# A fused attention and FP8 feed-forward block: the rounding of activations in three VectorE passes instead of four, with sizes from ScalarE

**Trace summary.** The page is one execution under the profiler, slowest core; times in us unless marked ns, Lnnn a source line. Parts: engine busy times, 40 slices in busy tenths (PEclk is TensorE's granted clock), DMA queues, the critical chain, the costliest instruction groups (busy, mean ns, idle before and its releaser), DMA issues.

```text
span 1129.9 us, 20968 instructions
## 1 busy us (share of the span) xinstructions
PE 951.9 (84%) x7706; PEld 392.6 (35%) x7706; DVE 862.9 (76%) x1450; ACT 657.5 (58%) x1343; POOL 312.8 (28%) x336
## 2 busy tenths in 40 slices
PE   4588788888999989998989999999899899984344
PEld 2233333333333333333434333333334343432222
DVE  7778788887777978787777877787978786437775
ACT  2156566677656666666656666666666665763322
POOL 3011333333101414132323232231414132443212
PEclk9998899999899999999999999999999999996766
DMA  7962422132582221215812121109521110000000
GB/s 149 141 181 65 123 60 81 54 93 57 124 119 59 67 68 30 59 40 122 126 44 68 59 58 40 49 22 168 83 69 30 29 41 10 2 10 10 10 10 19
DMA packets 157230, 74.87 MB, mean 66 GB/s; under 512 B 111096, under 2 KB 142920, under 8 KB 157128
## 3 DMA queue, kind: packets, MB, share of 16 engines
q1 hardware_dynamic: 155240, 67.70, 27.8%
q0 software_dynamic: 1760, 5.77, 1.8%
q10 hardware_dynamic: 128, 0.07, 0.0%
HBM read 43.28 MB, written 4.19 MB: 42 GB/s over the span
## 4 chain that ended last, share of the span: by engine, by line
PE 42%; DVE 39%; issue 11%; ACT 4%; POOL 3%; DVEq 0%; POOLq 0%; ACTq 0%
DVE mch L1063 18%; PE ps L860 13%; PE ps L836 8%; PE ps L881 6%; PE ps L779 5%; PE ps L904 3%; DVE ff L979 2%; DVE ff L975 2%; PE ps L784 2%; DVE ff L983 2%; ACT pr L629 1%; DVE upd L1106 1%; DVE cmb L1096 1%; PE ps L842 1%; DVE ff L1139 1%
## 5 line engine op out<-in xcount | busy, mean ns | idle before, releaser
L629 ACT ACTIVATE pr<-ps 128x512 f32<-128x512 f32 (+4 forms) x832 | 397.1, 530 | 226.3 <-PE ps L842 111.5
L1063 DVE TENSOR_REDUCE mch<-ps 128x2 f32<-128x1024 f32 (+4 forms) x416 | 432.9, 1055 | 62.8 <-PE ps L779 30.5
L860 PE MATMUL ps<-pr,vf 128*33 128x512 f32 (+4 forms) x1664 | 380.5, 537 | 0.0
L836 PE MATMUL ps<-qst,kst 97*64 97x512 f16 (+4 forms) x1600 | 250.3, 370 | 7.2 <-ACT pr L629 4.9
L779 PE MATMUL ps<-kTh,qTh 32*128 32x512 f16 (+4 forms) x832 | 155.3, 371 | 68.1 <-DVE mch L1063 45.7
L779 PEld LDWEIGHTS ps<-kTh,qTh 32*128 32x128 f16 x832 | 39.5, 91 | 282.3 <-DVE mch L1063 112.8
L836 PEld LDWEIGHTS ps<-qst,kst 97*64 97x64 f16 (+1 forms) x1600 | 77.4, 111 | 96.5 <-ACT pr L629 56.7
L860 PEld LDWEIGHTS ps<-pr,vf 128*33 128x33 f32 (+1 forms) x1664 | 86.7, 113 | 56.4 <-issue 4.3
L1139 DVE SCALAR_TENSOR_TENSOR ff<-ps,scs,wsb 128x352 f32<-128x352 f32 x56 | 32.6, 583 | 62.8 <-PE ps L881 62.8
L446 POOL TENSOR_TENSOR t_q<-ff 128x768 bf16<-128x768 f32 (+1 forms) x24 | 40.4, 1682 | 95.2 <-DVE ff L983 95.2
L881 PE MATMUL ps<-wgu,t_T 128*64 128x352 bf16 x768 | 65.2, 312 | 0.0
(11 more groups left out here) (149 smaller groups left out, 1164.2 us busy)
## 6 DMA issues: line engine op xcount, KB each, us to landing
kst<-kTh SPq DMA_DIRECT2D x128, 100.1 KB, 2.2
ksrc<-in_ctx SPq DMA_DIRECT2D x16, 768.0 KB
vf<-in_ctx SPq DMA_DIRECT2D x48, 256.0 KB, 5.5
kst<-kTl SPq DMA_DIRECT2D x64, 100.1 KB, 2.2
xs<-in_x SPq DMA_DIRECT2D x16, 256.0 KB, 4.2
qst<-qTh SPq DMA_DIRECT2D x128, 32.0 KB, 1.9
near<-in_ctx SPq DMA_DIRECT2D x4, 1024.0 KB, 6.9
out<-xs SPq DMA_DIRECT2D x16, 256.0 KB, 2.0
```

The lines of the kernel that those rows point to most:

```text
L629: nc.scalar.activation(pr[0:kn, n % NP, q0:S], ps[0:kn, j, q0:S], ACT.Exp, scale=SCALE).then_inc(ex_done, 1)
L836: last = nc.tensor.matmul(ps[a:e, j, q0:S], kst[s][0:ST, r, k0 + a:k0 + e], qst[s][0:ST, r, q0:S], start=True, stop=(t < DT))
L860: nc.tensor.matmul(ps[64 * j:64 * j + VW, 2 + pp % 2, q0:S], vf[0:kn, t, h, :], pr[0:kn, n % NP, q0:S], start=(t == 0), stop=(t == NT - 1) ...
L1063: nc.vector.tensor_reduce(mch[:, qt, 2 * hp:2 * hp + 2, c], both[:, :, 0:k1 - k0], AX.X, ALU.max).then_inc(dve_free, 1)
```

**Timings so far.**

- profiled execution: 1131.63 us
- its span: 1129.9 us
- TensorE matmul busy: 951.9 us (84%)
- VectorE busy: 862.9 us (76%)
- ScalarE busy: 657.5 us (58%)
- GpSimd busy: 312.8 us (28%)
- chain that ended last: TensorE 42%, VectorE 39%, ScalarE 4%, GpSimd 3% of the span
- its largest line: VectorE row maxima, L1063, 18% of the span

**Task.**

```python
# x (4, 512, 512), ctx (4, 1601, 512); 16 heads of 32; feed-forward width I = 1408
x = x + tanh(g_xattn) * mha(layernorm(x), ctx, ctx)      # causal at the end of ctx, masked bias -10000
h = layernorm(x).reshape(2048, 512)

def reorder_quantize(x, idx):                    # fp8(.) rounds to float8_e4m3
    scale = max(abs(x)) / (448 * 6)
    xr = (x / scale)[:, idx]
    scale_x = max(abs(xr), axis=1) / 448
    return fp8(xr / scale_x), scale_x, scale

# each linear layer rounds its weight rows to fp8 in the same way
t = silu(gate(h)) * up(h)                        # h rounded by rows (512 wide)
x = x + tanh(g_ffn) * down(t)                    # t rounded by rows (1408 wide)
```

**Change tried.** For the rows and the hidden activations the mask pass on VectorE is gone. ScalarE reads the unscaled values once more and writes their scaled absolute value into the buffer `m`, just before it scales the values themselves. VectorE then does the pass that turns `m` into the constant (with other constants, as `m` is now the size and not its power of two), the addition, and the subtraction as before. Two semaphores are new, and the wait for the buffer `m` moves to ScalarE with its first writer. Weights are rounded as before.

```diff
+    MIN_SIZE, SIZE_ROUND = 2.0 ** -6 * (1.0 + 2.0 ** -16), 2.0 ** 20 - 1.0
...
         def scale_rows(act, n):
-            xc, v = rows_of(n)[0:2]
+            xc, v, m = rows_of(n)[0:3]
             act.wait_ge(rscale_ready, n + 1)
+            nc.scalar.activation(m, xc, ACT.Abs, scale=scs[:, n % QT, 2:3]).then_inc(rows_sized, 1)
             nc.scalar.activation(v, xc, ACT.Copy, scale=scs[:, n % QT, 2:3]).then_inc(rows_scaled, 1)
...
         def scale_hidden(act, n, half_of):
-            v = t_v[tile_set(n)][:, H_COLS[half_of]]
+            v, m = t_v[tile_set(n)][:, H_COLS[half_of]], t_m[tile_set(n)][:, H_COLS[half_of]]
             act.wait_ge(hscale_ready, n + 1)
+            if n >= 1 and half_of == 0:
+                act.wait_ge(qt_ready, 2 * (before_in_set(n) + 1))
+            nc.scalar.activation(m, v, ACT.Abs, scale=scs[:, n % QT, 6:7]).then_inc(hidden_sized, 1)
             nc.scalar.activation(v, v, ACT.Copy, scale=scs[:, n % QT, 6:7]).then_inc(hidden_scaled, 1)
...
+        def scale_size(s, m):
+            s.step(nc.vector.tensor_scalar(m, m, MIN_SIZE, SIZE_ROUND, ALU.max, ALU.mult))
+
...
         def rows_round(dve, s, n):
             _, v, m, _, _ = rows_of(n)
+            dve.wait_ge(rows_sized, n + 1)
+            scale_size(s, m)
             dve.wait_ge(rows_scaled, n + 1)
-            take_exponent(s, v, m)
-            make_rounder(s, m)
             add_rounder(s, v, m).then_inc(qx_added, 1)
...
         def hidden_round(dve, s, n, half_of):
             v, m = t_v[tile_set(n)][:, H_COLS[half_of]], t_m[tile_set(n)][:, H_COLS[half_of]]
+            dve.wait_ge(hidden_sized, 2 * n + half_of + 1)
+            scale_size(s, m)
             dve.wait_ge(hidden_scaled, 2 * n + half_of + 1)
-            if n >= 1 and half_of == 0:
-                dve.wait_ge(qt_ready, 2 * (before_in_set(n) + 1))
-            take_exponent(s, v, m)
-            make_rounder(s, m)
             add_rounder(s, v, m).then_inc(qt_added, 1)
```

More of the change, by code:

```diff
@@ L291, in flamingo_gated_block @@
             sem(n) for n in ("hscale_ready", "hidden_scaled", "qt_added", "qt_ready", "qtT_mm", "dn_mm"))
+        rows_sized, hidden_sized = sem("rows_sized"), sem("hidden_sized")
         y_done, out_st = sem("y_done"), [sem(f"out_st{t}") for t in range(QT)]
```

**After the run.** The kernel now needs 1.6% less time.

The kernel after the change takes 1114.12 us, the median of 4 runs (1112.11 to 1116.41), against 1132.2 us before on the same chip: a ratio of 0.9841, 95% interval 0.9821 to 0.9862, or 18.1 us off.

The account below looks back on a forecast made before the run. The prediction took VectorE and TensorE handing work to each other as the bound, with ScalarE partly idle. 8 us from 12 attention tiles and 3 us from four tail tiles, together 11 us, gave 1121 us, range 1112 to 1128 us.

Parts of the forecast that it names:

- VectorE and TensorE hand the work to each other: Steps carrying a tile: chain runs between row maxima on VectorE; ScalarE waits for matmuls, 147.1 us ahead of 512-column exponentials.
- The masks are 1.61 us a tile: Rows and both hidden halves: one VectorE pass over each removed, 0.424 + 0.552 + 0.636 us, 26 us over 16 tiles.
- Exponentials behind an added pass start up to 0.9 us later: Attention steps: in-order ScalarE delays the next step's scores, so only 0.6 to 0.7 us a tile comes back.
- Twelve tiles gain it: Attention steps: 12 tiles at about 0.6 to 0.7 us each give 8 us.
- The tail gives 3 us: Last four tiles: mask stands in the chain, addition waits for ScalarE's second pass; 0.8 us a tile, 3 us.
- The strongest way to the other side: Attention steps: TensorE waits for late exponentials, 12 tiles lose some 0.9 us each, about 1140 us; slower by over 0.2%: 0.06.

**Why the prediction was right in direction and too small in size.**

The prediction was 1121 us, a gain of 11 us, with a range of 1112 to 1128; the kernel took 1114.1 us, a gain of 18.1 us. **The main cause of the gain is that VectorE's mask passes stood in the chain of the attention steps, and that ScalarE did its new passes there in time in which it had been waiting:** with the mask passes alone taken out a usual group of steps went from 59.79 to 58.40 us, with ScalarE's passes alone added it stayed at 59.79 us, and with both it took 58.49 us. A group is here the time from one hand-over of row maxima on VectorE to the next; the ten groups spoken of lie between the sixth and the sixteenth hand-over and hold the hidden rounding of tiles 0 to 9.

- *VectorE and TensorE hand the work to each other through the steps that carry a tile, and ScalarE waits.* Right for the ten groups: of their 601.4 us before, the chain that ended last lies for 259 us on VectorE, 280 us on TensorE and 20 us on ScalarE, none of these in the scaling passes; after the change ScalarE's part is 20 us again, none of it in the new passes.
- *The masks are 1.61 us a tile, 26 us in all.* The passes are that long; with them alone removed 22.4 us came off, 1.39 us for a usual group of steps.
- *Exponentials behind an added pass start up to 0.9 us later, the scores of the next step wait, and only 0.6 to 0.7 us a tile comes back.* This is the step that failed. 1.30 us a tile came back. The exponentials did start late, by 0.82 us behind the first half and 0.46 us behind the second in the kernel with the passes added and the masks kept, but the scores of the next step started within 0.01 us of their old place: TensorE was waiting for VectorE there. One step later the exponentials were on time again, since before the change they had waited 0.98 us for TensorE at that place and 0.67 us at the next. The prediction had named this idle time, 147.1 us ahead of the widest exponentials alone, and still charged nearly 1 us of the 1.61 us of masks for it without reading how much of it stood at the steps in question.
- *Twelve tiles gain it.* Ten groups do, 14.8 us together. Tile 10's hidden activations and later work fall into the last group and the tail, where there are no row maxima left to compute and VectorE is not what the matmuls wait for; at tile 10's down product the lead over the kernel before is 14.5 us, against 15.0 us at tile 9's. At that one tile the charge for late exponentials was right (below).
- *Not foreseen:* one of the ten groups gained 2.9 us, 1.5 us more than a group of the same kind, because a fall of TensorE's clock in it did not come (below).
- *The tail gives 3 us, 0.8 us a tile, as the addition waits for ScalarE's second pass.* The mechanism was right and the size near: 3.8 us from tile 11's down product to the last one. From the reciprocal to the first addition took 2.2 us before, 1.8 us after, and 1.6 us with the masks out and no passes on ScalarE.
- *The strongest way to the other side: 1140 us, if the exponentials behind the added passes are what TensorE waits for.* In the ten groups they are not. Even with the masks kept and the passes added, so with all of ScalarE's price and none of VectorE's gain, ten groups took 601.6 us against 601.4 us. That kernel's 1137.7 us lie 5.4 us over the one before, and the traces put the loss in the tail, 8.6 us there in the profiled execution, the longest of its four.

The step that failed holds where VectorE does not hold TensorE. In the last group there are no row maxima, and the scores behind tile 10's second added pass waited for the exponentials. The same matmuls on TensorE before, and then after the change:

```profile
981.83 0.36 PE L836 MATMUL ps<-qst,kst 97*64 97x449 f16 x2
```

```profile
967.04 0.38 PE L842 MATMUL ps<-qst,kst 97*64 97x449 f16 x2 [0.41 <-ACT pr L631]
```

At the last hand-over of row maxima the lead was 15.4 us; these scores start 14.8 us apart, and tile 10's down product comes with 14.5 us. From that hand-over to this product the three kernels with the added pass at tile 10 took 36.8 us, and the two without it 36.0 and 36.1 us: 0.8 us, close to the 0.9 us by which the prediction had expected exponentials to be late.

The parts add up in the profiled executions: 0.6 us up to the sixth hand-over, 14.8 us in the ten groups from there to the sixteenth (1.5 us of it from the clock), 4.1 us behind it (with the 0.8 us lost at tile 10 taken off), together 19.5 us of span. The medians differ by 18.1 us; the profiled execution after was the fastest of its four.

The new function, the absolute value, brought no further load of tables on ScalarE. These are the only two loads in the trace after, as many as before:

```profile
L696 ACT ACT_TABLE_LOAD x1 | 1.3, 1283 | 9.7 <-PE ps L928 9.7
L671 ACT ACT_TABLE_LOAD x1 | 1.3, 1283 | 0.0
```

The Trainium skill, in "ScalarE: Activation LUTs", section "Table sets: the hidden batching unit", says that cheap functions, the absolute value among them, are in every table set. The trace agrees, with 48 new passes among exponentials and hyperbolic tangents and no further load.

**What to carry to other kernels.**

Before work is moved to an engine with idle time, look in the timeline at the very steps that will carry it: the wait ahead of the next instruction there is what the added pass can use up for nothing, and here 0.98 and 0.67 us swallowed delays of up to 0.82 us that the prediction had charged at nearly 1 us a tile. The wait only helps while the engine that needs the results is held by something else: at the one tile where VectorE did not hold TensorE, 0.8 us was lost after all. Where the same code also runs in a serial stretch, price it there separately: in the tail of the profiled executions the added passes cost 8.6 us with the masks kept, and 1.2 us once VectorE's remaining pass could run beside them, both with some TensorE clock in them. The next limit looks near: TensorE's matmuls are busy for 55.7 of 58.7 us in a group after the change, so further passes taken off VectorE may not come back whole; no run here tests that.

**What the runs showed of the hardware.**

**TensorE's clock fell behind longer waits for VectorE.** In the longest of the ten groups (63.03 us before, 60.12 us after) TensorE before the change was busy 5.60 of 8.70 us behind VectorE, and then ran 4.3 us at a mean granted clock of 0.60, most of it at 1.2 of 2.4 GHz. Windows of TensorE before (us, PE busy, granted clock, DMA share, GB/s):

```profile
565.00:573.70 8.70, 5.60 (x42) 1.00 0.11 14
573.70:578.00 4.30, 4.26 (x30) 0.60 0.00 0
```

and after, in the same steps:

```profile
559.50:568.20 8.70, 6.61 (x46) 1.00 0.41 44
568.20:572.50 4.30, 4.23 (x44) 1.00 0.00 0
```

The kernel with the masks kept and the passes added shows the same fall (0.60 in 4.3 us) and the same 63.03 us; all three kernels with the masks out take 59.92 to 60.12 us there. So in these five traces the fall goes with the masks: with them TensorE waited 1.38 and 1.76 us for VectorE at the two halves; without them it waited 0.86 and 1.30 us after the change, and the clock stayed up, worth 1.5 us. The clock also decides part of the tail: tile 11's down product, 2.5 us at the full clock, took 3.7, 3.7, 4.1, 4.1 and 4.9 us in the five traces.

**An addition on VectorE took 2.23 us instead of 0.83 us beside GpSimd.** At tile 11 the second half's addition now falls together with GpSimd's subtraction of the first half (timeline after):

```profile
1011.41 1.98 POOL L448 TENSOR_TENSOR t_q<-ff 128x768 bf16<-128x768 f32 x1 [1.81 <-DVE ff L992]
1011.84 2.23 DVE L992 TENSOR_TENSOR ff<-ff 128x640 f32<-128x640 f32 x1
```

It ends 0.7 us after GpSimd does, nearly as if it had begun only then. Before the change the pass ahead of it met the same subtraction and took 1.97 us instead of 0.49 us. The Trainium skill, in "SBUF — State Buffer", section "SBUF: two separate sides", describes a port pair that the two engines share and that one instruction holds for its whole length while the other blocks, also for a VectorE operation with two SBUF inputs against a GpSimd operation that reads SBUF. This trace agrees, at 1.4 us for this one meeting.
